# Transposing the row maxima of a causal attention kernel whole, and splitting them into two parts after the transposition

## The chip, the cores and the metric

The kernel runs on one core of a Trainium2 chip. The time is the device time of one execution in microseconds (us); three executions of the kernel before took 1031.73, 1032.0 and 1033.17 us (median 1032.0).

A core has five engines with an instruction stream of their own: PE (TensorE, matrix products; a weight load and a matmul are separate instructions), DVE (VectorE), ACT (ScalarE), POOL (GpSimd) and SP (SyncE, which here only issues DMAs). They wait for each other by semaphores. Matrix products are written to PSUM banks; all other tiles are in SBUF.

## The reference

Token ids are split into two codes, embedded, projected and put through tanh. The result `h` (32 rows of 512 tokens with 64 channels) goes through causal attention and a linear layer:

```
x   = integers below 262137, shape (32, 512)
h   = tanh(concat(emb1[x // 128], emb2[x % 128]) @ W.T + b)
y   = layernorm(h)                                   # over the 64 channels
q, k, v = y @ Wq, y @ Wk, y @ Wv                     # 8 heads of 32
wei = q k^T / sqrt(32) + slope[head] * (s - t)       # s <= t, -inf otherwise
h   = h + softmax(wei) v, heads joined, @ Wo + bo
h   = h + layernorm(h) @ weight.T + bias
```

All of it is float32.

## The kernel before, in words

The batch has 32 rows; a row is one sequence of 512 tokens with 8 heads. The heads form two groups of four. Scores of one group are made in 10 PSUM banks of 128x512 (causal blocks alone, packed as 512, 384+128 and 256+256 columns), so a row has 20 steps, one bank each: steps 0 to 9 are group 0, steps 10 to 19 group 1.

The scores are computed twice. First PE multiplies the keys and queries that lie in `stack` (98 contraction rows: three parts of q and k, and two rows for the position bias) into `m_bank` (`max_scores`, L901), and DVE takes the causal row maxima out of it (`maxima`, L724: one instruction for a block and a short one that reads the accumulated maximum) into `row_max`. A group has 16 maxima for each of 128 partitions (4 heads, 4 blocks of 128 tokens). They are negated and split in two parts whose sum keeps the precision (`split_max`: L735 the high part, L738 the rest), transposed by PE (L991) to 2x16 partitions of 128, copied by ACT out of the PSUM bank (`copy_max_rows`, L569) and written by one DMA as rows 98 and 99 of `stack` (`load_max_rows`, L393). The second product (`weight_scores`, L919) then contracts over 100 rows and gives scores minus maximum in `s_bank`; ACT takes the exponential (L536), POOL adds up the tails of the sums (L343, L346, L349), and PE multiplies with the values (L936).

The order of each engine's instructions is written out by hand. Each engine has a table of jobs with a step and a name (`PE_JOBS`, `ACT_JOBS`, `DVE_JOBS`, `POOL_JOBS`): a job at step 21 belongs to step 1 of the row after, one at a step that ends in .5 comes behind that step's own bank. In one step PE does `max_scores` of the step, `weight_scores` of the row that is 16 steps behind (`LAG`), and its jobs; DVE does its jobs at the step, `maxima` of the step, then the jobs at .5; ACT does the jobs at the step, the exponential of the bank that is 16 steps behind, then the jobs at .5. So the second product of a group 0 begins in step 16 of the same row and that of a group 1 in step 6 of the next. The jobs named `max` are those above: DVE at 10 and 20, PE at 11 and 21, ACT at 12.5 and 22. `max_scores` of a step waits until DVE has taken the maxima of two steps before (two `m_bank`s).

Over the rows (`over_rows`): rows 0 to 3 and the last ones are written out, rows 4 to 29 are a hardware loop (L279) with two rows in its body, which every engine goes through on its own. So 12 times each engine's stream jumps back to the start of the body. On DVE the first thing in the body is `split_max` of group 1 of the row before.

SP's stream holds, for each row, 24 DMAs for `stack` (L404: q and k parts), the two of `load_max_rows` and one for the output (L415), all issued one after the other.

`b_bank` is a PSUM bank that several jobs use in turn, among them the transposition of the maxima, a part of the q and k products (L970, L971) and the transposition of the linear layer's input (L1012). L754 is a DVE instruction that reads a PSUM bank and an SBUF tile (as the new one does), L814 the DVE job after step 12, L473 and L462 are POOL's sum for the residual and its causal masking of `probs`.

Of the kernel before, what the change touches and what calls it, by code (L numbers as in the profile page):

```python
# [13 lines left out]
P = 128  # L31
# [35 lines left out]
            (-16, "qk", 1), (-13.5, "qk", 2), (-9, "qk", 3), (12.5, "max", 0), (14, "v", 0), (17, "v", 1),  # L67
# [3 lines left out]
            (-14.5, "qk", 1), (-12.5, "qk", 2), (-8.5, "qk", 3), (10, "max", 0), (20, "max", 1),  # L71
# [23 lines left out]
def build(nc, x, emb1, emb2, tok_w, tok_b, wq, wk, wv, wo, bo, ffn_w, ffn_b, out):  # L95
# [3 lines left out]
    with ExitStack() as ctx:  # L99
# [37 lines left out]
        row_max = [sb(f"row_max{g}", [P, HG, T]) for g in range(GROUPS)]  # L137
        unused = sb("unused", [P, 2, SEQ], BF16)
        nm_parts = [sb(f"nm_parts{g}", [P, 2, HG, T], F32R) for g in range(GROUPS)]
        nm_rows = [sb(f"nm_rows{g}", [2 * HG * T, P], F32R) for g in range(GROUPS)]  # L140
# [10 lines left out]
        tab_rest = sb("tab_rest", [P, 2, 2, C])  # L151

# [8 lines left out]
        tok = probs[:, 0, 1, 0, 0:P].bitcast(I32)  # L161
        tok_code = probs[:, 0, 1, 1, 0:2 * P].bitcast(I32).rearrange("p (e n) -> p e n", e=2)
# [48 lines left out]
        nm_split = sem("nm_split")  # L211
# [144 lines left out]
        def _(sp):  # L356
# [32 lines left out]
            def load_max_rows(row, d, g):  # L389
                if row.has(d):  # L390
                    n = row.b + d
                    sp.wait_ge(nm_row, 2 * n + g + 1)
                    sp.dma_start(stack[row.par(d)][ALIBI_ROWS:ALL_ROWS, 0, g * HG:(g + 1) * HG, :].bitcast(F32),  # L393
                                 nm_rows[g][:].bitcast(F32)).then_inc(nm_loaded[g], 16)
# [36 lines left out]
        def _(pool):  # L431
# [17 lines left out]
            step(pool.memset(ones[:], 1.0))  # L449
            assert count[0] == CONST_STEPS  # L450

# [62 lines left out]
        def _(act):  # L514
# [49 lines left out]
            def copy_max_rows(row, d, g):  # L564
                if row.has(d):
                    n = row.b + d
                    await_count(act, nm_loaded[g], 16 * n)
                    act.wait_ge(nmt_ready, 2 * n + g + 1)
                    act.copy(nm_rows[g][:], bank_of("max", g)[0:2 * HG * T, 0:P]).then_inc(nm_row, 1)  # L569
# [70 lines left out]
            work = {"rsqrt1": rsqrt_first, "x": x_high, "qk": qk_high, "v": copy_values, "max": copy_max_rows,  # L640
# [21 lines left out]
        def _(dve):  # L662
# [51 lines left out]
            def maxima(row, r):  # L714
                if not row.has(0):
                    return
                g, idx = divmod(r, UNIT_BANKS)
                half, k = divmod(idx, PAIR_BANKS)
                src = m_bank[r % 2]
                dve.wait_ge(m_ready, STEPS * row.b + r + 1)  # L720
                hold(dve)

                for hh, extent, col in bank_blocks(k):
                    ins = dve.tensor_tensor_reduce(out=unused[:, r % 2, col:col + extent * P],  # L724
                                                   in0=src[:, col:col + extent * P], in1=causal[:, SEQ - extent * P:SEQ],
                                                   scale=1.0, scalar=MASKED, op0=ALU.add, op1=ALU.max,
                                                   accum_out=row_max[g][:, 2 * half + hh, extent - 1:extent])
                ins.then_inc(m_used, 1)

            def split_max(row, d, g):  # L730
                if row.has(d):
                    n = row.b + d
                    await_count(dve, nmt_ready, 2 * (n - 1) + g + 1)
                    dve.wait_ge(m_used, STEPS * n + UNIT_BANKS * (g + 1))
                    dve.tensor_scalar(nm_parts[g][:, 0, :, :], row_max[g][:], -1.0, None,  # L735
                                      ALU.mult).then_inc(nm_high, 1)
                    dve.wait_ge(nm_high, 2 * n + g + 1)
                    dve.scalar_tensor_tensor(out=nm_parts[g][:, 1, :, :], in0=row_max[g][:], scalar=-1.0,  # L738
                                             in1=nm_parts[g][:, 0, :, :].bitcast(F32), op0=ALU.mult,
                                             op1=ALU.subtract).then_inc(nm_split, 1)  # L740
# [95 lines left out]
            work = {"tails": last_tails, "shift1": shift_first, "shift2": shift_second, "bn1": first_statistics, "moments1": first_moments, "x": x_low, "qk": qk_low, "max": split_max, "norm": normalise,  # L836
# [26 lines left out]
        def _(pe):  # L863
# [41 lines left out]
            def weight_scores(row, r):  # L905
# [8 lines left out]
                if idx == 0:  # L914
                    pe.wait_ge(nm_loaded[g], 16 * (n + 1))
# [134 lines left out]
CONST_STEPS = 7  # L1050
# [26 lines left out]
```

## Time and profile before

| | |
|---|---|
| median of the three executions | 1032.0 us |
| profiled execution: span from its first to its last instruction | 1029.3 us |
| PE busy | 903.5 us (88%) |
| PE weight loads busy (beside PE) | 637.8 us (62%) |
| DVE busy | 765.0 us (74%) |
| ACT busy | 699.9 us (68%) |
| POOL busy | 692.7 us (67%) |
| time of the chain that ended last: PE, issue, DVE, ACT | 71%, 10%, 8%, 5% |

The profiled execution has no time of its own beside its span; 2.7 us of the median lie outside it. "Issue" in the chain and behind an arrow is time in which an engine waited for nothing that the profile shows. SPq, DVEq and the like are the sequencer of the engine named. A row of the timeline gives the start in us, the duration, engine, line, operation, out<-in, and in brackets the engine's idle time before it with what ended it. A busy time counts an instruction from its start to its end, and a PE clock (PEclk) of 1.00 is the full speed.

### The profile page before, as it was taken

How to read it: one execution, taken by the hardware profiler on the slowest of the kernel's cores; microseconds unless marked ns; L12 is line 12 of the kernel's file. 1: busy time of each engine (PE TensorE's matmuls, PEld its weight loads, DVE VectorE, ACT ScalarE, POOL GpSimd, SP SyncE). 2: the span in 40 equal slices, each digit the busy share in tenths (PEclk: the TensorE clock that was granted, in tenths of full speed). 3: DMA queues.
4: the chain of work that ended last, by engine and by line, in shares of the span. 5: the costliest groups of instructions: out<-in, count | busy, mean ns of one | idle time of the engine just before them, and what ended most of it. 6: DMA issues, size and time to landing. Idle time of an engine off the chain costs nothing.

```text
span 1029.3 us, 27039 instructions
## 1 busy us (share of the span) xinstructions
PE 903.5 (88%) x7495; PEld 637.8 (62%) x7495; DVE 765.0 (74%) x3072; ACT 699.9 (68%) x1540; POOL 692.7 (67%) x839
## 2 busy tenths in 40 slices
PE   2768999989989898998989898998989899899985
PEld 2656666656656565666657566665656566566653
DVE  3448888868778686877868687886868778688762
ACT  3335787867857576875758677675868767577673
POOL 7003888876858587785868678585868858588850
PEclk8867999999989898998989899898989989899997
DMA  5636555555535454552545455354545535455400
GB/s 189 214 83 144 135 125 124 126 119 119 123 79 129 92 124 111 128 124 69 129 102 124 100 129 128 74 124 103 124 95 129 129 77 123 109 124 115 99 8 11
DMA packets 84776, 116.18 MB, mean 113 GB/s; under 512 B 30852, under 2 KB 34500, under 8 KB 83908
## 3 DMA queue, kind: packets, MB, share of 16 engines
q1 hardware_dynamic: 84680, 115.25, 47.6%
q14 instruction: 79, 0.65, 0.2%
q8 instruction: 17, 0.28, 0.1%
HBM read 9.09 MB, written 4.26 MB: 13 GB/s over the span
## 4 chain that ended last, share of the span: by engine, by line
PE 71%; issue 10%; DVE 8%; ACT 5%; SPq 2%; DMA 2%; DVEq 1%; ACTq 0%; POOL 0%; POOLq 0%
PE m_bank L901 18%; PE o_bank L936 15%; PE s_bank L919 14%; PE l_bank L949 6%; PE b_bank L1002 5%; DVE unused L724 3%; PE a_bank L981 3%; PE b_bank L1021 3%; ACT log_sum L576 2%; ACT probs L536 2%; PE a_bank L970 2%; PE a_bank L971 2%; DVE nm_parts L738 2%; SPq L404 1%; PE b_bank L1012 1%
## 5 line engine op out<-in xcount | busy, mean ns | idle before, releaser
L724 DVE CUSTOM_DVE_ANT_0 unused<-m_bank,causal 128x512 bf16<-128x512 f32 (+3 forms) x1024 | 457.2, 484 | 127.6 <-PE m_bank L901 105.7
L536 ACT ACTIVATE probs<-s_bank 128x512 f32<-128x512 f32 x640 | 370.4, 597 | 101.6 <-PE s_bank L919 98.4
L462 POOL TENSOR_SCALAR_AFFINE_SELECT probs<-probs 128x640 f32<-128x640 f32 (+2 forms) x384 | 173.0, 482 | 281.2 <-ACT probs L536 280.9
L901 PE MATMUL m_bank<-stack 98*128 98x512 f32 (+3 forms) x1024 | 313.8, 369 | 26.7 <-DVE row_max L724 18.1
L919 PE MATMUL s_bank<-stack 100*128 100x512 f32 (+3 forms) x1024 | 279.1, 335 | 20.4 <-ACT probs L536 20.3
L901 PEld LDWEIGHTS m_bank<-stack 98*128 98x128 f32 x1024 | 181.8, 198 | 172.8 <-DVE row_max L724 76.8
L343 POOL TENSOR_TENSOR tail<-probs 128x768 f32<-128x768 f32 x124 | 227.1, 1832 | 10.3
L919 PEld LDWEIGHTS s_bank<-stack 100*128 100x128 f32 x1024 | 189.6, 197 | 45.4 <-issue 18.2
L936 PE MATMUL o_bank<-probs,values 128*32 128x512 f32 (+3 forms) x2048 | 197.7, 460 | 2.1 <-DVE mixed L767 2.1
L346 POOL TENSOR_TENSOR tail<-tail,probs 128x512 f32<-128x512 f32 x124 | 159.0, 1282 | 9.7
L349 POOL TENSOR_TENSOR tail<-tail,probs 128x256 f32<-128x256 f32 x124 | 90.7, 731 | 9.7
L724 DVE DVE_READ_ACCUMULATOR2_ANT row_max<- 128x1 f32 x1024 | 83.8, 82 | 0.0
L551 ACT ACTIVATE nat<-a_bank 128x512 fp32r<-128x512 f32 x64 | 38.1, 595 | 55.6 <-PE a_bank L971 55.4
L936 PEld LDWEIGHTS o_bank<-probs,values 128*32 128x32 f32 x2048 | 44.6, 111 | 37.8 <-issue 13.1
L1002 PE MATMUL b_bank<-wo_sb,mixed 128*128 128x64 f32 x512 | 62.3, 275 | 2.3 <-DVE mixed L767 2.3
L754 DVE SCALAR_TENSOR_TENSOR nat<-a_bank,nat 128x512 fp32r<-128x512 f32 x64 | 44.1, 689 | 24.1 <-ACT nat L551 24.1
L1002 PEld LDWEIGHTS b_bank<-wo_sb,mixed 128*128 128x128 f32 x512 | 59.6, 192 | 3.0 <-issue 3.0
L735 DVE TENSOR_SCALAR nm_parts<-row_max 128x16 fp32r<-128x16 f32 x64 | 30.9, 482 | 37.4 <-issue 34.8
L576 ACT ACTIVATE log_sum<-l_bank 128x512 f32<-128x512 f32 x64 | 38.6, 603 | 26.6 <-PE l_bank L949 26.6
L949 PE MATMUL l_bank<-tail,ones 128*32 128x384 f32 x512 | 54.3, 497 | 0.0
L612 ACT ACTIVATE x<-h_all,shift,rstd 128x128 f32 (+1 forms) x128 | 52.8, 502 | 0.5 <-DVE shift L821 0.5
L991 PE MATMUL b_bank<-ident,nm_parts 128*32 128x128 f32 x64 | 18.2, 284 | 39.0 <-DVE nm_parts L738 39.0
(104 smaller groups left out, 1146.6 us busy)
## 6 DMA issues: line engine op xcount, KB each, us to landing
stack<-nat SPq DMA_DIRECT2D x768, 128.0 KB, 2.3
stack<-codes_scratch SPq DMA_DIRECT2D x3, 2048.0 KB, 9.7
out_dram<-out_sb SPq DMA_DIRECT2D x32, 128.0 KB, 2.2
probs<-codes_scratch SPq DMA_DIRECT2D x4, 256.0 KB, 6.7
probs<-codes_scratch SPq DMA_DIRECT2D x1, 1024.0 KB, 11.8
stack<-nm_rows SPq DMA_DIRECT2D x64, 16.0 KB
probs<-in_L_attn_Wq_dram SPq DMA_DIRECT2D x2, 64.0 KB, 4.4
probs<-in_L_attn_Wk_dram SPq DMA_DIRECT2D x2, 64.0 KB, 3.7
```

The source lines that it names most:

```text
L343: eng.tensor_tensor(sums, banks[:, 0:3:2, P:4 * P], banks[:, 1:4:2, 0:3 * P], ALU.add).then_inc(tail_two, 1)
L346: eng.tensor_tensor(sums[:, :, P:3 * P], sums[:, :, P:3 * P], banks[:, 4, :].rearrange("p (h s) -> p h s", h=2), ALU.add).then_inc(tail_th ...
L349: eng.tensor_tensor(sums[:, :, 2 * P:3 * P], sums[:, :, 2 * P:3 * P], banks[:, 1:4:2, 3 * P:4 * P], ALU.add).then_inc(tail_done, 1)
L462: ins = pool.affine_select(out=part, in_=part, compare_op=ALU.is_ge, fill=0.0, base=0, pattern=[[0, width], [1, P]], channel_multiplier=-1)
L536: act.activation(probs[:, g, half, k, :], s_bank[idx % 2][:], ACT.Exp).then_inc(exp_done, 1)
L576: act.activation(log_sum[:], l_bank[:], ACT.Ln).then_inc(sum_log, 1)
L724: ins = dve.tensor_tensor_reduce(out=unused[:, r % 2, col:col + extent * P], in0=src[:, col:col + extent * P], in1=causal[:, SEQ - extent ...
L901: ins = pe.matmul(dst[:, col:col + extent * P], st[0:ALIBI_ROWS, 0, head, diag:diag + P], st[0:ALIBI_ROWS, 1, head, 0:extent * P], start=T ...
L919: ins = pe.matmul(dst[:, col:col + extent * P], st[0:ALL_ROWS, 1, head, first:first + P], st[0:ALL_ROWS, 0, head, first:SEQ], start=True, ...
L936: ins = pe.matmul(o_bank[hh * D:(hh + 1) * D, i * P:SEQ], values[row.par(d)][:, i, g * HG + hh, :], probs[:, g, hh // 2, k, col:col + SEQ ...
L949: ins = pe.matmul(l_bank[hh * D:(hh + 1) * D, first:last], ones[:], weights, start=True, stop=True, skip_group_check=True)
L1002: ins = pe.matmul(bank_of("y")[:, t * C:(t + 1) * C], mixed[g][:, t * P:(t + 1) * P], wo_sb[:, g, :], start=(g == 0), stop=(g == GROUPS - 1))
```

## The change

The high part of the negated maxima is no longer made before the transposition. `row_max` becomes a tile of 128x128, of which the first 16 columns hold the maxima as before and the others stay zero (two memsets on POOL at the start). PE transposes the whole tile to a 128x128 part of `b_bank` as soon as DVE has taken the group's last maxima. ACT then negates the first 16 partitions of the bank into `nm_hi` (`max_high`), and DVE computes the rest from the bank and `nm_hi` into `nm_lo` (`max_low`). Each of them is 16x128. They go into `stack` by two DMAs of one contraction row each, both behind DVE's signal; `weight_scores` waits for both. The jobs' steps become: DVE 12.5 and 22, ACT 12 and 22, PE 11 and 21 as before. A wait on the transposition of the row before is added ahead of the first maxima of a group; `tab_rest`, a tile used only in the setup, now lies in `probs`.

```diff
-ACT_JOBS = [... (12.5, "max", 0), (14, "v", 0), (17, "v", 1), (22, "max", 1), ...
+ACT_JOBS = [... (12, "max", 0), (14, "v", 0), (17, "v", 1), (22, "max", 1), ...
-DVE_JOBS = [... (10, "max", 0), (20, "max", 1), ...
+DVE_JOBS = [... (12.5, "max", 0), (22, "max", 1), ...
...
-        row_max = [sb(f"row_max{g}", [P, HG, T]) for g in range(GROUPS)]
+        row_max = [sb(f"row_max{g}", [P, P]) for g in range(GROUPS)]
-        nm_parts = [sb(f"nm_parts{g}", [P, 2, HG, T], F32R) for g in range(GROUPS)]
-        nm_rows = [sb(f"nm_rows{g}", [2 * HG * T, P], F32R) for g in range(GROUPS)]
+        nm_hi = [sb(f"nm_hi{g}", [HG * T, P], F32R) for g in range(GROUPS)]
+        nm_lo = [sb(f"nm_lo{g}", [HG * T, P], F32R) for g in range(GROUPS)]
...
                     sp.wait_ge(nm_row, 2 * n + g + 1)
-                    sp.dma_start(stack[row.par(d)][ALIBI_ROWS:ALL_ROWS, 0, g * HG:(g + 1) * HG, :].bitcast(F32),
-                                 nm_rows[g][:].bitcast(F32)).then_inc(nm_loaded[g], 16)
+                    for at, part in ((ALIBI_ROWS, nm_hi[g]), (ALIBI_ROWS + 1, nm_lo[g])):
+                        sp.dma_start(stack[row.par(d)][at:at + 1, 0, g * HG:(g + 1) * HG, :].bitcast(F32),
+                                     part[:].bitcast(F32)).then_inc(nm_loaded[g], 16)
...
+            for g in range(GROUPS):
+                step(pool.memset(row_max[g][:], 0.0))
...
-            def copy_max_rows(row, d, g):
+            def max_high(row, d, g):
-                    await_count(act, nm_loaded[g], 16 * n)
+                    await_count(act, nm_loaded[g], 32 * n)
                     act.wait_ge(nmt_ready, 2 * n + g + 1)
-                    act.copy(nm_rows[g][:], bank_of("max", g)[0:2 * HG * T, 0:P]).then_inc(nm_row, 1)
+                    act.mul(nm_hi[g][:], bank_of("max", g)[0:HG * T, 0:P], -1.0).then_inc(nm_high, 1)
...
+                if idx == 0:
+                    await_count(dve, nmt_ready, 2 * (row.b - 1) + g + 1)
                 dve.wait_ge(m_ready, STEPS * row.b + r + 1)
...
-            def split_max(row, d, g):
+            def max_low(row, d, g):
                 if row.has(d):
                     n = row.b + d
-                    await_count(dve, nmt_ready, 2 * (n - 1) + g + 1)
-                    dve.wait_ge(m_used, STEPS * n + UNIT_BANKS * (g + 1))
-                    dve.tensor_scalar(nm_parts[g][:, 0, :, :], row_max[g][:], -1.0, None,
-                                      ALU.mult).then_inc(nm_high, 1)
                     dve.wait_ge(nm_high, 2 * n + g + 1)
-                    dve.scalar_tensor_tensor(out=nm_parts[g][:, 1, :, :], in0=row_max[g][:], scalar=-1.0,
-                                             in1=nm_parts[g][:, 0, :, :].bitcast(F32), op0=ALU.mult,
-                                             op1=ALU.subtract).then_inc(nm_split, 1)
+                    dve.scalar_tensor_tensor(out=nm_lo[g][:], in0=bank_of("max", g)[0:HG * T, 0:P], scalar=-1.0,
+                                             in1=nm_hi[g][:].bitcast(F32), op0=ALU.mult,
+                                             op1=ALU.subtract).then_inc(nm_row, 1)
...
                 if idx == 0:
-                    pe.wait_ge(nm_loaded[g], 16 * (n + 1))
+                    pe.wait_ge(nm_loaded[g], 32 * (n + 1))
...
-                    pe.wait_ge(nm_split, 2 * n + g + 1)
-                    pe.transpose(bank_of("max", g)[0:2 * HG * T, 0:P],
-                                 nm_parts[g][:].bitcast(F32).rearrange("p a h t -> p (a h t)"),
-                                 ident[:]).then_inc(nmt_ready, 1)
+                    pe.wait_ge(m_used, STEPS * n + UNIT_BANKS * (g + 1))
+                    pe.transpose(bank_of("max", g)[:, 0:P], row_max[g][:], ident[:]).then_inc(nmt_ready, 1)
```

The instructions of DVE at the head of the loop's body before, from the last maxima of a row (group 1) to the first of the next row; L279 is the loop itself (L260 in the changed file), ISA rows without operands are register operations or waits, an ISA row with `unused` is the maxima instruction.

```order
L724 ISA row_max1 128x1
L279 UNCONDITIONAL_BRANCH
L279 ISA
L734 ISA [waits nmt_ready]
L735 TENSOR_SCALAR nm_parts1<-row_max1 128x16 [waits m_used]
L737 ISA
L738 SCALAR_TENSOR_TENSOR nm_parts1<-row_max1,nm_parts1 128x16 [waits nm_high]
L720 ISA
L724 ISA unused,row_max0<-m_bank0,causal 128x512 [waits m_ready]
L724 ISA row_max0 128x1
```

The same place now:

```order
L260 UNCONDITIONAL_BRANCH
L260 ISA
L706 ISA [waits nmt_ready]
L710 ISA unused,row_max0<-m_bank0,causal 128x512 [waits m_ready]
L710 ISA row_max0 128x1
L706 REGISTER_ALU
L710 ISA unused,row_max0<-m_bank1,causal 128x384 [waits m_ready]
L729 REGISTER_ALU
L730 TENSOR_TENSOR xs1<-a_bank,xs1 64x512 [waits xh_done]
L720 REGISTER_ALU
L721 SCALAR_TENSOR_TENSOR nm_lo1<-b_bank,nm_hi1 16x128 [waits nm_high]
```

The two instructions on the maxima are gone from the head of the body, the first maxima of the row stand third, and one instruction on the transposed maxima stands behind the maxima of the second step and `x_low`. Counted in the compiled programs, DVE has 571 instructions ahead of the body and 315 in it before, and 559 and 307 now.

DVE in steps 10 to 12 of a row before; `nm_parts0` and `row_max0` belong to group 0, the rows with `row_max1` are the maxima of group 1's first steps (step 12 is the second 128x512).

```order
L268 REGISTER_ALU
L735 TENSOR_SCALAR nm_parts0<-row_max0 128x16 [waits m_used,nmt_ready]
L737 ISA
L738 SCALAR_TENSOR_TENSOR nm_parts0<-row_max0,nm_parts0 128x16 [waits nm_high]
L720 REGISTER_ALU
L724 ISA unused,row_max1<-m_bank0,causal 128x512 [waits m_ready]
L724 ISA row_max1 128x1
L821 SCALAR_TENSOR_TENSOR shift2<-mv2,rstd2 128x4 [waits rstd2_done,x2_ready]
```

Step 12 now:

```order
L787 BN_STATS bn1<-h_all 128x6
L706 REGISTER_ALU
L710 ISA unused,row_max1<-m_bank0,causal 128x512 [waits m_ready]
L710 ISA row_max1 128x1
L720 ISA
L721 SCALAR_TENSOR_TENSOR nm_lo0<-b_bank,nm_hi0 16x128 [waits nm_high]
L793 REGISTER_ALU
L797 BN_AGGR mv1<-bn1 128x2 [waits bn1_done,rstd1_done]
```

Group 0's work on the maxima has left step 10, ahead of the transposition, and its second half stands behind the maxima of step 12. On SP the one DMA L393 of a group has become two (L375, `nm_hi` and `nm_lo`) that follow each other.

## Rows read from the trace of the kernel before

**Rows 1.** The page's busy times by engine and its chain by engine

```profile
PE 903.5 (88%) x7495; PEld 637.8 (62%) x7495; DVE 765.0 (74%) x3072; ACT 699.9 (68%) x1540; POOL 692.7 (67%) x839
...
PE 71%; issue 10%; DVE 8%; ACT 5%; SPq 2%; DMA 2%; DVEq 1%; ACTq 0%; POOL 0%; POOLq 0%
```

**Rows 2.** Stretches: busy time of each engine (instructions), PE clock, DMA share, GB/s

```profile
301.30:327.80 26.50, 25.70 (x214) 18.17 (x210) 22.70 (x96) 21.15 (x47) 21.58 (x26) 1.00 0.55 126
327.80:361.50 33.70, 28.88 (x214) 20.08 (x210) 23.61 (x97) 21.36 (x47) 21.39 (x26) 0.90 0.43 99
346.60:353.40 6.80, 6.73 (x34) 4.76 (x38) 4.35 (x18) 2.16 (x4) 0.69 (x1) 0.50 0.01 2
...
995.70:1003.00 7.30, 6.26 (x55) 4.19 (x59) 3.75 (x14) 4.01 (x9) 1.78 (x4) 1.00 0.01 2
```

**Rows 3.** Waits: engine, tile and line <- what ended it: total, times, longest

```profile
PE b_bank L991 <- DVE nm_parts L738: 39.0, 14, 3.5
...
DVE nm_parts L735 <- issue: 34.8, 12, 3.0
...
DVE unused L724 <- issue: 10.1, 12, 2.2
```

**Rows 4.** Timeline of one turn of the loop, PE, DVE and POOL

```profile
341.63 0.45 PE L919 MATMUL s_bank<-stack 100*128 100x512 f32 x1
...
343.30 0.17 DVE L735 TENSOR_SCALAR nm_parts<-row_max 128x16 fp32r<-128x16 f32 x1 [2.91 <-issue]
343.35 1.80 POOL L343 TENSOR_TENSOR tail<-probs 128x768 f32<-128x768 f32 x1
343.51 1.67 DVE L738 SCALAR_TENSOR_TENSOR nm_parts<-row_max,nm_parts 128x16 fp32r<-128x16 f32 x1
...
345.33 0.27 PE L991 MATMUL b_bank<-ident,nm_parts 128*32 128x128 f32 x1 [3.25 <-DVE nm_parts L738]
...
345.92 0.69 DVE L724 CUSTOM_DVE_ANT_0 unused<-m_bank,causal 128x512 bf16<-128x512 f32 x1 [0.74 <-issue]
...
346.67 0.80 PE L901 MATMUL m_bank<-stack 98*128 98x512 f32 x1 [1.07 <-DVE row_max L724]
```

**Rows 5.** Timeline of the first turn of the loop, DVE

```profile
223.87 0.29 DVE L735 TENSOR_SCALAR nm_parts<-row_max 128x16 fp32r<-128x16 f32 x1 [2.61 <-issue]
224.20 0.18 DVE L738 SCALAR_TENSOR_TENSOR nm_parts<-row_max,nm_parts 128x16 fp32r<-128x16 f32 x1
226.53 0.69 DVE L724 CUSTOM_DVE_ANT_0 unused<-m_bank,causal 128x512 bf16<-128x512 f32 x1 [2.16 <-issue]
```

**Rows 6.** DMA queues in the stretch 340 to 349: packets, MB, share

```profile
q14 instruction: 3, 0.02, 0.7%
```

**Rows 7.** Timeline, group 0, steps 10 to 16: ACT, SP, DVE, PE

```profile
304.25 0.24 ACT L569 CAST nm_rows<-b_bank 32x128 fp32r<-32x128 f32 x1
...
304.52 0.65 SPq L393 DMA_DIRECT2D stack<-nm_rows  x1
...
304.86 0.67 DVE L724 CUSTOM_DVE_ANT_0 unused<-m_bank,causal 128x512 bf16<-128x512 f32 x1
...
308.22 0.19 PEld L919 LDWEIGHTS s_bank<-stack 100*128 100x128 f32 x1
```

**Rows 8.** All instructions of L754: duration in ns, min/median/max

```profile
L754 DVE SCALAR_TENSOR_TENSOR nat<-a_bank,nat x64: 684/690/693, 36.8 to 947.7; 128x512 fp32r<-128x512 f32 x64
```

**Rows 9.** All issues of L393: duration in ns, min/median/max

```profile
L393 SPq DMA_DIRECT2D stack<-nm_rows x64: 616/656/697, 84.3 to 991.6; - x64
```

**Rows 10.** L404's DMAs: from issue to landing in us

```profile
DMA to landing us min/median/max: 2.3/2.3/4.3
```

**Rows 11.** Timeline at a row's start without a turn, DVE and PE

```profile
314.03 0.49 DVE L735 TENSOR_SCALAR nm_parts<-row_max 128x16 fp32r<-128x16 f32 x1
...
315.87 0.50 PE L901 MATMUL m_bank<-stack 98*128 98x512 f32 x1 [0.15 <-DVE row_max L724]
```

More of the change, by code:

```diff
@@ L66 @@
 ACT_JOBS = [(-26, "rsqrt1", 0), (-21.5, "apply1", 0), (-21.5, "apply1", 1), (-19.5, "x", 0), (-17, "qk", 0),
-            (-16, "qk", 1), (-13.5, "qk", 2), (-9, "qk", 3), (12.5, "max", 0), (14, "v", 0), (17, "v", 1),
+            (-16, "qk", 1), (-13.5, "qk", 2), (-9, "qk", 3), (12, "max", 0), (14, "v", 0), (17, "v", 1),
             (22, "max", 1), (35.5, "log", 0), (35.5, "norm", 0), (44, "log", 1), (44, "norm", 1),
@@ L70 @@
 DVE_JOBS = [(-28, "bn1", 0), (-27, "moments1", 0), (-25, "shift1", 0), (-18.5, "x", 0), (-16.5, "qk", 0),
-            (-14.5, "qk", 1), (-12.5, "qk", 2), (-8.5, "qk", 3), (10, "max", 0), (20, "max", 1),
+            (-14.5, "qk", 1), (-12.5, "qk", 2), (-8.5, "qk", 3), (12.5, "max", 0), (22, "max", 1),
             (22.5, "tails", 0), (26.5, "tails", 1), (31.5, "tails", 2), (37.5, "norm", 0), (38, "tails", 3),
@@ L150, in build @@
         tabs = sb("tabs", [P, 2, 3, C], BF16)
-        tab_rest = sb("tab_rest", [P, 2, 2, C])
         stage = probs[:, 0, 0, 0:2, :].rearrange("p a c -> p (a c)")[:, 0:3 * H * D]
@@ L161, in build @@
         tok = probs[:, 0, 1, 0, 0:P].bitcast(I32)
+        tab_rest = probs[:, 0, 1, 0, 2 * P:4 * P].rearrange("p (e k c) -> p e k c", e=2, k=2)
         tok_code = probs[:, 0, 1, 1, 0:2 * P].bitcast(I32).rearrange("p (e n) -> p e n", e=2)
@@ L210, in build @@
         nm_high = sem("nm_high")
-        nm_split = sem("nm_split")
         nmt_ready = sem("nmt_ready")
@@ L638, in copy_out @@
                     act.copy(out_sb[:], bank_of("fo")[:, 0:T * C].rearrange("p (t c) -> p t c", t=T)).then_inc(out_ready, 1)
-            work = {"rsqrt1": rsqrt_first, "x": x_high, "qk": qk_high, "v": copy_values, "max": copy_max_rows,
+            work = {"rsqrt1": rsqrt_first, "x": x_high, "qk": qk_high, "v": copy_values, "max": max_high,
                     "log": log_sums, "norm": invert_sums, "rsqrt2": rsqrt_second, "apply1": first_layernorm, "apply2": second_layernorm, "ft": copy_ffn_in, "fo": copy_out}
@@ L726, in maxima @@
                                                    scale=1.0, scalar=MASKED, op0=ALU.add, op1=ALU.max,
-                                                   accum_out=row_max[g][:, 2 * half + hh, extent - 1:extent])
+                                                   accum_out=row_max[g][:, (2 * half + hh) * T + extent - 1:
+                                                                         (2 * half + hh) * T + extent])
                 ins.then_inc(m_used, 1)
-            def split_max(row, d, g):
+            def max_low(row, d, g):
                 if row.has(d):
                     n = row.b + d
-                    await_count(dve, nmt_ready, 2 * (n - 1) + g + 1)
-                    dve.wait_ge(m_used, STEPS * n + UNIT_BANKS * (g + 1))
-                    dve.tensor_scalar(nm_parts[g][:, 0, :, :], row_max[g][:], -1.0, None,
-                                      ALU.mult).then_inc(nm_high, 1)
                     dve.wait_ge(nm_high, 2 * n + g + 1)
-                    dve.scalar_tensor_tensor(out=nm_parts[g][:, 1, :, :], in0=row_max[g][:], scalar=-1.0,
-                                             in1=nm_parts[g][:, 0, :, :].bitcast(F32), op0=ALU.mult,
-                                             op1=ALU.subtract).then_inc(nm_split, 1)
+                    dve.scalar_tensor_tensor(out=nm_lo[g][:], in0=bank_of("max", g)[0:HG * T, 0:P], scalar=-1.0,
+                                             in1=nm_hi[g][:].bitcast(F32), op0=ALU.mult,
+                                             op1=ALU.subtract).then_inc(nm_row, 1)
             def x_low(row, d, _):
@@ L834, in last_tails @@
                     add_tails(dve, LAST, pair)
-            work = {"tails": last_tails, "shift1": shift_first, "shift2": shift_second, "bn1": first_statistics, "moments1": first_moments, "x": x_low, "qk": qk_low, "max": split_max, "norm": normalise,
+            work = {"tails": last_tails, "shift1": shift_first, "shift2": shift_second, "bn1": first_statistics, "moments1": first_moments, "x": x_low, "qk": qk_low, "max": max_low, "norm": normalise,
                     "y": residual, "bn2": second_statistics, "moments2": second_moments}
@@ L1049 @@
 LOADS = 6 + 4
-CONST_STEPS = 7
+CONST_STEPS = 7 + GROUPS
 BIAS_STEPS = CONST_STEPS + 2 + 4 + 2 * H + 2 + 2 * H
```

## The prediction

> **What bounds the kernel now.** I read the page first, then stretches of the loop, the sums of waits, and the timeline at the places where the waits lie. PE is busy for 903.5 us of 1029.3 and carries 71% of the chain that ended last; "issue", time in which an engine waits for nothing that the profile shows, carries 10% [rows 1]. So what counts is when PE stands still or runs slowly.
>
> The stretches tell where. From one L735 to the next, a row inside the loop's body takes 26.50 us, with PE busy for 25.70 of them at full clock. A row that spans the jump back takes 33.70 us, and the granted clock is 0.90 [rows 2]. The jump costs 33.70 − 26.50 = 7.2 us, and there are 12 of it: 86 us of the span. The timeline of one jump shows its parts [rows 4]. PE ends its last matmul at 341.63 + 0.45 = 342.08. DVE then idles 2.91 us for "issue" before L735, the second instruction on the maxima (L738) takes 1.67 us beside POOL's L343, and L724 follows only at 345.92. PE does one transposition in between and goes on at 346.67, when DVE has taken the first maxima. So PE lost 346.67 − 342.08 − 0.27 = 4.3 us. After that the clock is 0.50 from 346.60 to 353.40, that is 1.2 instead of 2.4 GHz [rows 2]. The rest of the 7.2 us, 2.9 us, is what this clock costs. Sums over all jumps: L735 waits 12 times for issue, 34.8 us together; L724 12 times, 10.1 us; and PE's transposition waits 39.0 us for L738 [rows 3].
>
> **The change at the jump.** Is it POOL that holds up DVE, or something in DVE's own stream? The first jump tells: there L735 and L738 take 0.29 and 0.18 us, nothing holds them, and yet L724 starts only at 226.53, after 2.16 us of issue [rows 5]. From L735 to L724 it is 226.53 − 223.87 = 2.66 us, and in the other jump 345.92 − 343.30 = 2.62 us with L738 slow. So DVE's stream stops twice at every jump, for 2.6 to 2.9 us each, always between the same two instructions, the second time right behind L738; POOL's part is covered by it. A queue of instruction transfers moves 3 packets in that stretch [rows 6]. I read this as code being loaded: the jump needs the block at the start of the body, and five instructions later the stream enters the next block.
>
> The Trainium skill (Runtime: NRT & Kernel Launch, section Instruction fetch mechanics) says that a stream is refilled in blocks of 256 instructions, in sequence, and that a jump out of the window of two blocks has to load its target first. The trace agrees with the first stop. By the same page a step to the next block in sequence is mostly hidden; these 2.16 us contradict that where only five instructions stand before it. If the page held here, L724 would be late only for the time from L735 to the end of L738, 345.18 − 343.30 = 1.9 us, and the change would give 12 x 1.9 = 23 us at the jumps instead of the 30 below.
>
> The change takes 571 − 559 = 12 instructions out of DVE's stream ahead of the body. If the border between blocks stays where it is in the stream, 5 + 12 = 17 instructions of the body lie before it instead of five. In the new order these hold the maxima of steps 0 and 1 and `x_low`, up to the new `max_low`. The first stop stays (the jump is still out of reach), the second then falls behind work that PE does not need at once. L724 can start some 0.15 us after the first stop, at 343.30 + 0.15 = 343.45, where it now starts at 345.92. PE, which went on 0.75 us after that start (346.67 − 345.92), goes on at 344.2: 2.5 us earlier. The second block is asked for when it was before, so it has come by about 345.7, when the two maxima (about 1.7 us, by the rows in step 0 and 1) and `x_low` are nearly done. The transposition no longer waits for DVE. Gain: 12 x 2.5 = 30 us. Bounds: 0 if the second stop goes along with the instructions, 12 x 4.3 = 52 us if PE would not stop at all. I take 30.
>
> **The clock.** PE would then stand still for 4.3 − 2.5 = 1.8 us instead of 4.3. In the tail of the run, where PE is busy for 6.26 of 7.30 us with two gaps, the clock stays at 1.00 [rows 2]; behind the gaps of 4.3 us it fell each time. 1.8 us lies nearer to the first. What may go is 12 x 2.9 = 35 us; the bounds are 0 and 35. I take half, 17 us, since no row shows a gap of this size inside the dense part, and since some DVE work is late there too.
>
> **The change in steps 10 to 16.** This is what the change costs. Before, DVE's two instructions stood at step 10, ACT's copy started at 304.25, and the DMA was issued at 304.52 [rows 7]. Now `max_high` runs on ACT (the same 0.24 us, a little earlier, ahead of an exponential that has slack), and `max_low` stands on DVE behind the maxima of step 12, which end at 304.86 + 0.67 = 305.53. Its duration is not in the trace. The same kind of instruction, with one operand in PSUM, takes 0.69 us for 512 elements of a partition [rows 8]; with 128 elements it is shorter by at most 384 elements, some 0.4 us. I take 0.29, bounds 0.17 (L738 without POOL beside it, [rows 5]) and 0.69. So DVE signals at 305.83. SP issues the first DMA then, and the second 0.66 us later [rows 9], at 306.5. The DMAs of L404 land 2.3 us after their issue [rows 10], so the second row is there at 308.8. PE's first weight load for it now starts at 308.22 [rows 7]: a new stop of about 0.6 us, in each of the 32 rows, on the engine that bounds. 32 x 0.6 = +19 us. Bounds: 0 (half the bytes, a shorter landing, PE itself a little late) and 32 x 1.2 = 38 us (`max_low` at 0.69, a landing 0.2 longer). DVE's other work in steps 12 and 13 is 0.3 us later, which its wait for PE before step 14 hides. SP's next issue, L404, comes at 308.23, after both, so nothing is queued behind.
>
> For group 1 the same chain is issued at about 317 and 317.7 and lands by 320; its first user is step 6 of the row, past 321. That is hidden.
>
> **The rest.** At a row's start without a jump DVE no longer has L735 and L738 (314.03 and on, about 1.1 us until L724) ahead of the first maxima; PE waited 0.15 us there [rows 11]. 20 such rows give −3 us. PE's whole transposition costs what it did, and its weight load of 128 columns instead of 32 about 0.1 us, hidden beside matmuls in most rows; the memsets on POOL at the start lie beside the loading of the tables. +0.5 us.
>
> **Sum.** −30 − 17 + 19 − 3 + 0.5 = −30.5. The span goes from 1029.3 to 998.8; the median lies 1032.0 − 1029.3 = 2.7 us above the span, so 1001.5, say 1002 us.
>
> **Rivals.**
> The clock falls at every jump all the same: the 17 us don't come, 1018.5 us. For it: the idle stretch is not gone, only shortened, and what follows is held up by `x_low`. Against it: the gaps in the tail. Chance 0.25.
> The clock never falls: 17 us more, 984 us. Chance 0.18.
> Slower than before: the second stop is not tied to a place in the stream but comes with the first instructions after the jump, whichever they are, or the border lies otherwise. Then the first maxima wait for both loads, as L724 does now; PE gains nothing, the clock falls as before, and the DMA of one more row costs its 19 us: 1032 + 19 − 3 + 0.5 = 1048.5 us. It decides from the point at which the second block must be there before L710 can run. For it: at both jumps shown the first maxima came 2.6 to 2.7 us after the first instruction. Against it: this was so whether L738 took 0.18 or 1.67 us, so it was no instruction's own time. Chance 0.14; a part of this is the milder case in which the border falls between the first and the second maxima.
> Neither half does anything, because the new stop on the DMA eats what the jump gives: −30 − 3 + 33 = 0, with 1.0 us for each row: 1032 us. Chance 0.04.
> By the skill's rule of the two blocks, a body that fits into the window would not load at all at the jump. With 307 instructions it spans three blocks, so this should not be; it would give 86 us in place of 47, thus 1002 − 39 = 963 us. Chance 0.03.
>
> **Range and chances.** The forecast itself (the clock holds at some jumps, 993 to 1011 us) has 0.36. Faster by over 0.2% (2 us, about what a measurement of this kernel can tell from no change): 0.36 + 0.25 + 0.18 + 0.03 = 0.82; the same 0.04; slower 0.14. From 982 to 1034 us 0.83 is held; the slower rival and the one without any load are left out.
>
> **What would show it.** Right: at each jump one stop of DVE for issue before L710 and none before PE's next matmul but about 0.9 us of DVE's work; PE's idle stretch there 1.8 us; PE's weight load for a group 0 waiting some 0.6 us for `nm_lo`'s DMA, 32 times; the row inside the body near 27 us. The stretch after the jump shows PEclk 1.00 or 0.50, which decides between the first three cases. Wrong: a second stop before L710; no wait on `nm_lo`; or transfers that hold up something else, such as the stack of the next row.

## The result, and the profile after

The changed kernel takes 985.1 us (median of four, 981.7 to 987.0) against 1031.9 us: a ratio of 0.9535, with a 95% interval of 0.9509 to 0.956. The forecast was 1002 us, 982 to 1034. The kernel became faster by 47 us, 16 more than forecast. The profiled execution shown here has a span of 980.0 us; it is the fastest of the four.

The page's busy times and its chain, which answer to [rows 1]:

```profile
PE 884.5 (90%) x7495; PEld 634.8 (65%) x7495; DVE 718.8 (73%) x3008; ACT 696.5 (71%) x1540; POOL 695.6 (71%) x841
...
PE 77%; issue 8%; ACT 5%; SPq 3%; DVE 3%; DMA 3%; DVEq 1%; ACTq 0%
```

DVE's share of the chain falls from 8% to 3%, the time in which nothing is seen to be waited for (issue) from 10% to 8%; PE is still the engine that bounds.

One jump of the loop (PE, DVE and POOL, the timeline), which answers to [rows 4]:

```profile
388.59 0.45 PE L902 MATMUL s_bank<-stack 100*128 100x512 f32 x1
...
388.87 0.27 PE L974 MATMUL b_bank<-ident,row_max 128*128 128x128 f32 x1
...
390.32 1.81 POOL L324 TENSOR_TENSOR tail<-probs 128x768 f32<-128x768 f32 x1
390.45 0.69 DVE L710 CUSTOM_DVE_ANT_0 unused<-m_bank,causal 128x512 bf16<-128x512 f32 x1 [3.10 <-issue]
...
391.07 0.55 DVE L710 CUSTOM_DVE_ANT_0 unused<-m_bank,causal 128x384 bf16<-128x384 f32 x1
...
391.20 0.50 PE L884 MATMUL m_bank<-stack 98*128 98x512 f32 x1 [2.06 <-DVE row_max L710]
```

DVE still stops for 3.10 us, but once: the first maxima run right behind it, and the second maxima follow without a gap. PE's transposition no longer waits for DVE, and PE stands still for 2.06 us where it stood still for 4.3. At the other eleven jumps it is 2.02 to 2.13 us.

Stretches from one first maxima of group 1 to the next row's, so with the row's start in the middle as in [rows 2]: one row without a jump and three with one (columns as there, the clock is the third number from the end):

```profile
292.30:318.30 26.00, 25.36 (x212) 18.23 (x212) 21.49 (x92) 21.00 (x48) 21.54 (x25) 1.00 0.56 128
318.30:349.30 31.00, 28.44 (x212) 19.95 (x211) 21.63 (x92) 21.16 (x48) 21.48 (x25) 0.89 0.47 107
375.30:404.90 29.60, 27.05 (x211) 18.87 (x210) 21.52 (x92) 21.09 (x47) 21.34 (x25) 0.94 0.49 110
431.20:459.60 28.40, 25.79 (x212) 18.22 (x212) 21.42 (x92) 21.29 (x48) 21.51 (x25) 1.00 0.52 117
```

A jump costs 31.00 − 26.00 = 5.0, 3.6 or 2.4 us, where the one of [rows 2] cost 7.2. The stop is nearly the same at all of them; they differ in the clock. It falls to 0.50 for some 6.8 us behind three of the twelve jumps, for some 3.4 us behind three, and not at all behind six; in the kernel before it fell for some 6 to 7 us behind all twelve. And a row without a jump is shorter as well, 26.00 instead of 26.50 us, which the prediction had the other way.

The new DMA, as the line's own view and the sums of waits give it (its time to landing in us, then waits as in [rows 3]):

```profile
DMA to landing us min/median/max: 1.8/1.8/3.2
```

```profile
PEld s_bank L902 <- DMA stack<-nm_lo: 2.8, 3, 1.3
...
PE s_bank L902 <- DMA stack<-nm_lo: 1.0, 2, 0.7
```

The forecast had PE waiting 32 times for the low part, 19 us. Its weight load waited three times, 2.8 us in all, and the matmul itself twice, 1.0 us.

### The profile page after: what moved, and what is told of

Its sections match the earlier page's. It is cut to its first block, busy times and chain, and to the rows that moved or that the text cites. A ratio compares the mean times of both kernels' runs of the same rounds, so it can differ in the third digit from the quotient of the medians.

```text
span 980.0 us, 27018 instructions
## 1 busy us (share of the span) xinstructions
PE 884.5 (90%) x7495; PEld 634.8 (65%) x7495; DVE 718.8 (73%) x3008; ACT 696.5 (71%) x1540; POOL 695.6 (71%) x841
## 4 chain that ended last, share of the span: by engine, by line
PE 77%; issue 8%; ACT 5%; SPq 3%; DVE 3%; DMA 3%; DVEq 1%; ACTq 0%
PE m_bank L884 18%; PE o_bank L919 17%; PE s_bank L902 16%; PE b_bank L983 6%; PE l_bank L932 6%; PE a_bank L964 3%; PE b_bank L1002 3%; SPq L386 2%; ACT log_sum L560 2%; ACT probs L520 2%; PE a_bank L953 2%; PE a_bank L954 2%; DVE unused L710 1%; PE b_bank L993 1%; PE m_bank L865 1%
## 5 line engine op out<-in xcount | busy, mean ns | idle before, releaser
L884 PE MATMUL m_bank<-stack 98*128 98x512 f32 (+3 forms) x1024 | 309.1, 364 | 35.8 <-DVE row_max L710 29.0
L884 PEld LDWEIGHTS m_bank<-stack 98*128 98x128 f32 x1024 | 179.0, 195 | 173.1 <-issue 79.1
L902 PEld LDWEIGHTS s_bank<-stack 100*128 100x128 f32 x1024 | 187.1, 194 | 46.8 <-issue 17.2
L919 PE MATMUL o_bank<-probs,values 128*32 128x512 f32 (+3 forms) x2048 | 194.0, 452 | 2.4 <-DVE mixed L750 2.4
L983 PE MATMUL b_bank<-wo_sb,mixed 128*128 128x64 f32 x512 | 65.4, 283 | 2.3 <-DVE mixed L750 2.3
L983 PEld LDWEIGHTS b_bank<-wo_sb,mixed 128*128 128x128 f32 x512 | 62.6, 200 | 3.0 <-issue 3.0
L573 ACT ACTIVATE logv<-mv,eps 128x4 f32<-128x4 f32 x64 | 18.6, 291 | 45.4 <-DVE mv L776 42.1
L750 DVE TENSOR_TENSOR mixed<-o_bank,inv_sum 128x512 f32<-128x512 f32 x64 | 43.7, 684 | 5.6 <-ACT inv_sum L568 5.6
```

The source lines that it names most:

```text
L884: ins = pe.matmul(dst[:, col:col + extent * P], st[0:ALIBI_ROWS, 0, head, diag:diag + P], st[0:ALIBI_ROWS, 1, head, 0:extent * P], start=T ...
L902: ins = pe.matmul(dst[:, col:col + extent * P], st[0:ALL_ROWS, 1, head, first:first + P], st[0:ALL_ROWS, 0, head, first:SEQ], start=True, ...
L919: ins = pe.matmul(o_bank[hh * D:(hh + 1) * D, i * P:SEQ], values[row.par(d)][:, i, g * HG + hh, :], probs[:, g, hh // 2, k, col:col + SEQ ...
L983: ins = pe.matmul(bank_of("y")[:, t * C:(t + 1) * C], mixed[g][:, t * P:(t + 1) * P], wo_sb[:, g, :], start=(g == 0), stop=(g == GROUPS - 1))
```

## Experiments

All times are medians; the kernel before took 1032.2 to 1032.6 us beside them.

### Where does the border between code blocks lie, and is there one?

Theory A is the prediction's: a block of DVE's code ends a few instructions into the body, and the second stop lies there. Theory B gives the gain at the jump only to the two instructions that are gone from the head of the body. Two kernels move the border back in the changed kernel, one moves it forward in the kernel before, and neither changes any work.

```diff
             for b in range(4):
                 iteration(Row(b, b % 2, False))
+            if eng.engine == mybir.EngineType.DVE:
+                for _ in range(12):          # 15 in the second kernel
+                    hold(eng)                # one semaphore increment
             with eng.Fori(2, BATCH // 2 - 1) as pair:
```

> The changed kernel with 12 semaphore increments on DVE just ahead of the loop, so that its body starts at the instruction count of before (571) and, if code comes in blocks, five instructions of the body lie before the border again. Theory A (a border between code blocks stops DVE a second time at each jump): the first maxima still run at once (they are instructions 4 and 5 now), the second maxima come 2.6 us after the first instruction, so PE's next-but-one score product is late by 1 to 1.5 us at each of 12 jumps and the clock falls more often: 997 to 1015 us. Theory B (the gain at the jump comes only from DVE's two instructions, held up by POOL, being gone from the head of the body): no change, 985 us.

> The same with 15 increments, so that only two instructions of the body lie before the border and the first maxima lie behind it. Theory A: DVE stops twice before the first maxima, PE's idle stretch at the jump grows from 2.1 to about 4.6 us, the clock falls at all 12 jumps: 985 + 12 x 2.5 + about 20 for the clock, 1018 to 1037 us. Theory B: no change, 985 us.

And in the kernel before (`maxima`):

```diff
                 dve.wait_ge(m_ready, STEPS * row.b + r + 1)
-                hold(dve)
+                if not (is_row(row.b, 1) and r < 12):
+                    hold(dve)
```

> The kernel before with 12 DVE instructions fewer ahead of the loop (the increments that stand behind 12 of the waits of row 1), so that 17 instructions of the body lie before the border, and nothing else changed. Theory A: the second stop is gone, but the first maxima still stand behind the two instructions on the maxima, of which one is held up beside POOL until 345.2 us in the jump shown: they start 0.7 us earlier at 11 jumps and 2.2 us at the first: 1032 - 10 = 1022 us, 1015 to 1026. A rival that gives the border alone the whole gain at the jump: 990 to 1000 us. Theory B: no change, 1032 us.

| instructions of the body ahead of the border | kernel before | changed kernel |
|---|---|---|
| 17 | 1012.1 | 985.1 |
| 5 | 1031.9 | 1010.4 |
| 2 | | 1027.7 |

Twelve semaphore increments outside the loop cost 25 us, fifteen cost 43 us, and taking twelve out of the kernel before saves 20. The two slower kernels lie in theory A's ranges, and theory B is refuted. The stop is where the count puts it. With five instructions ahead of the border (the timeline of DVE and PE at a jump) it comes between the first and the second maxima:

```profile
401.13 0.69 DVE L713 CUSTOM_DVE_ANT_0 unused<-m_bank,causal 128x512 bf16<-128x512 f32 x1 [3.15 <-issue]
...
403.56 0.56 DVE L713 CUSTOM_DVE_ANT_0 unused<-m_bank,causal 128x384 bf16<-128x384 f32 x1 [1.74 <-issue]
...
404.40 0.80 PE L887 MATMUL m_bank<-stack 98*128 98x384 f32 x2 [1.21 <-DVE row_max L713]
```

PE's first stop is as in the changed kernel, and a second of 1.21 us follows; the clock now falls behind all twelve jumps. The Trainium skill (Runtime: NRT & Kernel Launch, section Instruction fetch mechanics) has the code fetched in blocks in sequence, and the step to the next mostly hidden. A border that stays at one count of the stream agrees with the blocks. Behind a jump the step is hidden in these runs where 17 instructions stand ahead of the border, and not where five do. In a stream without jumps it is hidden throughout: with DVE's stream written out (the kernel before, in the next experiment) all of DVE's waits for issue are

```profile
DVE unused L728 <- issue: 0.6, 2, 0.4
```

(In the changed kernel written out the profile puts 41.3 us to issue, in 63 waits of mostly 0.66 us that stand right ahead of the first maxima of a group, so at a place in the work and not at a count of instructions; what ends them is not shown.) That the stops are code being fetched is supported by the queue of instruction transfers. At the jump of [rows 4] it moves one packet between 341.0 and 341.5 and one between 343.5 and 344.0, each some 2 us ahead of the end of a stop (343.30 and 345.92). Over the whole run it moves 79 packets, and 42 when DVE alone is written out (the kernel before, and the same written out):

```profile
q14 instruction: 79, 0.65, 0.2%
```

```profile
q14 instruction: 42, 0.34, 0.1%
```

With two instructions ahead of the border, both stops come before the first maxima and look like one:

```profile
406.66 0.69 DVE L713 CUSTOM_DVE_ANT_0 unused<-m_bank,causal 128x512 bf16<-128x512 f32 x1 [5.50 <-issue]
...
407.42 0.73 PE L887 MATMUL m_bank<-stack 98*128 98x512 f32 x1 [4.47 <-DVE row_max L713]
```

The kernel before with the border moved gave 20 us and not the 10 expected. Its jump shows why the stop itself gave little (DVE and PE):

```profile
395.84 1.66 DVE L739 SCALAR_TENSOR_TENSOR nm_parts<-row_max,nm_parts 128x16 fp32r<-128x16 f32 x1
397.42 0.68 DVE L725 CUSTOM_DVE_ANT_0 unused<-m_bank,causal 128x512 bf16<-128x512 f32 x1
...
398.16 0.50 PE L902 MATMUL m_bank<-stack 98*128 98x512 f32 x1 [0.25 <-DVE row_max L725]
```

The second stop is gone, but L739 beside POOL still takes 1.66 us, and the first maxima are only some 0.7 us earlier. The rest lies in the clock; the two stretches behind this jump:

```profile
398.60:401.90 3.30, 3.30 (x17) 2.07 (x16) 2.37 (x9) 0.60 (x1) 0.94 (x2) 0.53 0.03 7
401.90:408.00 6.10, 5.61 (x45) 4.20 (x44) 4.66 (x16) 5.28 (x10) 1.36 (x3) 0.98 0.10 22
```

The clock is back after some 3.4 us here, and not after the 6.8 us of [rows 2]. So it is behind eight of the twelve jumps of this kernel; behind three it falls for some 6.8 us, behind the first not at all. That was not in the expectation. Priced by the changed kernel's rows (31.00 − 28.40 = 2.6 us for a long fall, 1.2 us for a short one) the falls cost 17 us here and 31 in the kernel before; with the 10 us expected of the stop this estimate gives 24 us for the 20 measured.

### What do the jumps cost in all, and what does the change give without them?

DVE alone is written out for all rows; the other engines keep their loop.

```diff
         def over_rows(eng, iteration):
+            if eng.engine == mybir.EngineType.DVE:
+                for b in range(BATCH + 2):
+                    iteration(Row(b, b % 2, False))
+                return
```

Of the changed kernel:

> The changed kernel with DVE's stream written out for all 34 rows, without a jump; the other engines keep their loop. If the jump's price is DVE's alone (both theories), a pair of rows takes what two rows inside the body take, 52.1 us instead of 55.5 on average: 985 - 12 x 3.4 = 944 us, 938 to 952. A rival: another engine's jump stands behind DVE's and stops PE as well, or the long stream stops at every border: 960 to 985 us.

Of the kernel before:

> The kernel before with DVE's stream written out for all 34 rows, without a jump; the other engines keep their loop. The difference to the changed kernel in the same form (940.9 us) is what the change gives or costs outside the jumps. A row inside the body takes 26.5 us in the kernel before and 26.05 in the changed one. Theory A (the change also makes each row shorter, by taking DVE's two instructions from the place ahead of the first maxima): 940.9 + 32 x 0.45 - 3 for the slower first rows, 952 us, 948 to 956. Rival (the prediction's own sum: 0.6 us more for each row by the DMA, 0.15 less at the row's start): 930 us.

They took 940.9 and 952.0 us, both as expected. DVE's jumps therefore cost 1032.2 − 952.0 = 80 us in the kernel before and 985.1 − 940.9 = 44 us in the changed one, and the jumps of the other engines are not what PE waits for. Of the change's 47 us, 36 belong to the jumps and 11 to the rows. The interval of each ratio is about 3 us to either side, so these two parts are known to some 5 us. Twenty rows of each in one stretch (before first, changed second):

```profile
276.95:806.04 529.09, 513.86 (x4203) 362.51 (x4201) 454.13 (x1882) 424.08 (x941) 430.61 (x501) 1.00 0.55 125
```

```profile
274.02:795.14 521.12, 509.33 (x4202) 364.71 (x4201) 429.58 (x1840) 421.58 (x940) 430.79 (x501) 1.00 0.56 127
```

That is 26.45 and 26.06 us for a row, at full clock in both, and about what a row without a jump took in the loop (26.50 and 26.00).

### Why is a row shorter?

My theory was that DVE's two instructions no longer stand ahead of the first maxima of the next group. In the kernel before, DVE written out, I put them behind these maxima, and in a second kernel put PE's transposition a step later as well.

```diff
-DVE_JOBS = [... (10, "max", 0), (20, "max", 1), ...
+DVE_JOBS = [... (10.5, "max", 0), (20.5, "max", 1), ...
 # the second kernel, in addition:
-PE_JOBS = [... (11, "max", 0), ... (21, "max", 1), ...
+PE_JOBS = [... (12, "max", 0), ... (22, "max", 1), ...
-ACT_JOBS = [... (12.5, "max", 0), ... (22, "max", 1), ...
+ACT_JOBS = [... (13, "max", 0), ... (22.5, "max", 1), ...
```

> The same, and DVE's two instructions on the maxima stand at 10.5 and 20.5, behind the first maxima of the next group, instead of ahead of them at 10 and 20. Theory A (what a row gains is that nothing stands ahead of the first maxima): most of the 11 us are gained by this alone, 941 to 945 us. Rival (it is the work itself, two instructions with a wait between them and POOL beside them, wherever they stand): 949 to 953 us, as the run before; the transposition comes 0.7 us later here and could cost PE some of it.

> The kernel before with DVE written out, DVE's two instructions behind the first maxima (10.5 and 20.5) as in the run that took 957 us, and PE's transposition one step later as well (12 and 22, ACT's copy half a step later), so that PE doesn't come to it before the two are done. If a row gains because neither the first maxima nor the transposition stands behind DVE's two instructions, the waits of PE on the row maxima and on the split are both gone: 941 to 946 us. If the one step costs more than it gives (the DMA of group 0 is then just in time), 950 to 960.

The first took 957.2 us, worse than the 952.0 it started from and outside what either theory gave. The sums of waits of the kernel it started from:

```profile
PE m_bank L905 <- DVE row_max L728: 9.0, 35, 0.9
...
PEld b_bank L995 <- issue: 2.4, 5, 1.2
...
PE b_bank L995 <- DVE nm_parts L742: 1.2, 2, 0.9
```

And with the two instructions behind the maxima:

```profile
PEld b_bank L995 <- issue: 17.9, 37, 1.4
PEld b_bank L995 <- DVE nm_parts L742: 8.5, 26, 0.3
PE b_bank L995 <- DVE nm_parts L742: 3.3, 5, 1.1
PE m_bank L905 <- DVE row_max L728: 3.3, 7, 0.9
```

PE's wait for the maxima falls from 9.0 to 3.3 us, as thought, but PE now comes to the transposition before the split is done. One wait is exchanged for another. In the second kernel the wait for the split is gone (0.3 us are left), but PE's wait for the maxima is back, at another step of the row:

```profile
PE m_bank L905 <- DVE row_max L728: 8.8, 40, 0.6
```

It took 948.5 us, with an interval of its ratio from 0.9143 to 0.9205 (944 to 950.5 us). The kernel that it is compared with has 0.9195 to 0.9262 (949 to 956 us), so by the times the gain is hardly clear of the noise. Twenty rows of it:

```profile
274.81:799.31 524.50, 509.56 (x4202) 362.87 (x4201) 435.88 (x1880) 422.61 (x940) 430.74 (x501) 1.00 0.55 127
```

26.22 us for a row: 0.23 of the 0.39 us between the two kernels. By the medians it is 952.0 − 948.5 = 3.5 of 11 us. So taking the two instructions out of the way of the maxima and the transposition gives between a third and 0.6 of the rows' gain. The expectation that both waits of PE would be gone is refuted, and neither 941 to 946 us nor the rival's 950 to 960 was met. What the rest is, I have not separated: why a row is shorter is shown in part. In the changed kernel the two instructions themselves are gone, and DVE is busy for 429.58 instead of 435.88 us.

### Is the new DMA just in time?

```diff
-for at, part in ((ALIBI_ROWS, nm_hi[g]), (ALIBI_ROWS + 1, nm_lo[g])):
+for at, part, lo, hi in ((ALIBI_ROWS, nm_hi[g], 0, 2), (ALIBI_ROWS, nm_hi[g], 2, HG),
+                         (ALIBI_ROWS + 1, nm_lo[g], 0, HG)):
```

> The changed kernel with DVE written out (940.9 us), and the high part's DMA split in two by heads, so that the low part's DMA is issued as the third, 0.6 us later. In the trace of the changed kernel the low part lands 1.8 us after its issue, at 298.43, and PE's first use is at 298.51. If the row is there just in time, as these numbers say, nearly all of the 0.6 us falls on PE in group 0 of each row: 940.9 + 32 x 0.5 = 957 us, 950 to 961. If there is slack that the trace hides, 941 to 944.

It took 965.0 us, 24 us more, so 0.75 us for each row, and above the expected 950 to 961. The sums of waits, and SP's issues in one row:

```profile
PEld s_bank L907 <- DMA stack<-nm_lo: 30.2, 34, 1.8
PE s_bank L907 <- DMA stack<-nm_lo: 21.4, 32, 1.6
```

```profile
296.31 1.42 SPq L380 DMA_DIRECT2D stack<-nm_hi  x2
...
297.77 0.56 SPq L380 DMA_DIRECT2D stack<-nm_lo  x1
```

PE waits 32 times, once a row, for 21.4 / 32 = 0.67 us. The low part is issued 297.77 − 296.31 = 1.46 us behind the first DMA and not 0.61, so 0.85 us later and not the expected 0.6; the slack is the difference to 0.67, some 0.2 us. The place that the prediction named for the wait is the right one; in the changed kernel the low part is only there some 0.6 us earlier than the prediction worked out. The reverse test, both DMAs issued earlier in the written-out kernel:

```diff
-DVE_JOBS = [... (12.5, "max", 0), (22, "max", 1), ...
+DVE_JOBS = [... (12, "max", 0), (22, "max", 1), ...
```

> The changed kernel with DVE written out (940.9 us), and max_low of group 0 at step 12, ahead of that step's maxima, so that both DMAs are issued 0.6 us earlier. Waits of PE for the low part's DMA are 4 us in all in the run with DVE written out; they go, and 0.27 us of DVE work stands ahead of the maxima of step 12, where DVE has no slack in every row: 937 to 942 us. It is also the kernel that should be the shortest of all.

It took 942.0 us (ratio 0.9116, 0.9089 to 0.9143), no different from 940.9 (0.9129, 0.9102 to 0.9156). PE's matmuls wait 0.9 us in all for the low part, and 2.8 us in the kernel that it is compared with. The DMA costs the written-out kernel nothing that can be measured, and in the changed kernel these waits were 1.0 us.

### Is it PE's standing still that lowers the clock?

```diff
                     pe.wait_ge(m_used, STEPS * n + UNIT_BANKS * (g + 1))
+                    if g == 1 and row.looped and row.parity == 0:
+                        for i in range(17):
+                            pe.transpose(bank_of("max", g)[:, P:2 * P], ident[:], ident[:])
                     pe.transpose(bank_of("max", g)[:, 0:P], row_max[g][:], ident[:]).then_inc(nmt_ready, 1)
```

> The changed kernel (loop on all engines) with 17 transpositions of the identity into unused columns of the same bank ahead of the transposition at each jump, so that PE works for about 1.8 of the 2.1 us in which it stands still there. No output depends on them. After some jumps of the changed kernel the clock falls to 0.50 (pairs of rows of 57.1 and 55.9 us) and after others it doesn't (54.3). If PE's idle stretch is what lowers it, every pair takes 54.3 us: 985 - 13 = 972 us, 967 to 977. If the fall has another cause, 985 us or a little more.

It took 971.8 us, as expected. PE's work at a jump and two pairs of rows:

```profile
334.96 2.02 PE L976 MATMUL b_bank<-ident 128*128 128x128 f32 x17
...
337.34 0.50 PE L884 MATMUL m_bank<-stack 98*128 98x512 f32 x1 [0.25 <-DVE row_max L710]
```

```profile
278.60:332.90 54.30, 52.93 (x441) 38.36 (x437) 42.84 (x185) 42.32 (x95) 43.01 (x51) 1.00 0.54 123
332.90:387.30 54.40, 53.01 (x441) 38.37 (x437) 43.01 (x185) 42.39 (x95) 43.08 (x51) 1.00 0.54 123
```

DVE stops as before, but the clock stays at 1.00 behind all twelve jumps. Useless work in the gap is worth 985.1 − 971.8 = 13 us: that is what the clock still costs in the changed kernel. Why the same gap lets the clock fall behind six jumps and not behind the other six stays open.

## Why the prediction was right, and where it was not

**The mechanism at the jump was right.** DVE's stream stopped twice; the border is fixed in the stream; 12 instructions fewer and two instructions out of the way leave one stop ahead of the first maxima, and PE goes on earlier: 2.06 us of idle time forecast as 1.8. The table of the border kernels shows that both halves were needed: the border alone gives 20 us (1012.1), the two instructions' going alone 22 (1010.4, the rows' gain with it), both 47. The slower rival (the second stop comes with whatever runs first) is refuted by the same kernels, since the stop moves with the border; only with two instructions ahead of the border does its case come, 1027.7 us.

**The jump's sum was too large.** 30 us for the stop and 17 for the clock were forecast, 47; measured were 80 − 44 = 36. The prediction took the 7.2 us of one jump for all twelve, but every other jump of the kernel before costs a us less. The row ahead of those in [rows 2]:

```profile
268.51:301.30 32.79, 27.96 (x214) 19.37 (x210) 23.51 (x96) 21.35 (x47) 21.41 (x26) 0.90 0.44 101
```

That is 32.79 − 26.50 = 6.3 us, so a jump cost 6.8 us on the mean, 4.3 by the stop and 2.5 by the clock. The clock then cost 12 x 2.5 = 30 us and not 35; 13 us are left, as the filled gap showed, so it gave back 17, the forecast. The stop alone still costs 28.40 − 26.00 = 2.4 us where the clock doesn't fall, so it gave 12 x 1.9 = 23 us and not 30. By the rows that is 40 us, by the medians 36; the difference is within the 5 us to which the medians tell it.

**The step that failed is the DMA's, +19 us.** It measured about nothing: 1.0 us of waits. The term took the landing time of L404's DMAs, 2.3 us [rows 10], and L393's issue of 0.66 us [rows 9]. The timeline of the changed kernel at a group 0 (DVE, SP, PE), which answers to [rows 7]:

```profile
295.73 0.27 DVE L721 SCALAR_TENSOR_TENSOR nm_lo<-b_bank,nm_hi 16x128 fp32r<-16x128 f32 x1
...
296.02 0.56 SPq L375 DMA_DIRECT2D stack<-nm_hi  x1
296.63 0.59 SPq L375 DMA_DIRECT2D stack<-nm_lo  x1
298.51 0.19 PEld L902 LDWEIGHTS s_bank<-stack 100*128 100x128 f32 x1
```

The estimate of `max_low`, 0.29 us, was right (0.27), and so was the issue (0.61 us apart). But these DMAs land 1.8 us after their issue: the low part is there at 296.63 + 1.8 = 298.43, and PE first needs it at 298.51. 0.5 us in one duration, multiplied by 32 rows on the engine that bounds, is 16 us, and made this the term with the largest error. The bound of 0 in the prediction held.

**The rows' own gain was too small.** −3 us were forecast from the 0.15 us that PE was seen to wait at a row's start; −11 were measured, with the DMA's cost already in it. The visible wait was not all of it: of the 0.50 us between the rows without a jump, 0.34 are PE's busy time, which fell from 25.70 us [rows 2] to 25.36. Why it fell is not shown.

In total the errors went opposite ways (jumps −36 for −47, rows −11 for +16.5), so that it was partly luck that the sum missed by no more than 16.5 us, and the time lay between the forecast and the rival in which the clock never falls (984 us). That this rival has the measured time is chance: the clock does fall behind six of the twelve jumps.

## What to carry to other kernels

Look at the head of a hardware loop in the trace for stops of an engine that wait for nothing, and count the instructions from the jump to the second one: where a code border lies so close behind the jump, moving it by a few instructions outside the loop can pay; here it was worth 20 to 25 us, 2% of the kernel. The loop of the one engine that stops can be written out while the others keep theirs: that took this kernel to 940.9 us, 4.5% below the changed one. Before a stalled operand's cost is multiplied by the rows, take the duration from a transfer of the same shape, or carry both ends through to the forecast.

## What the hardware showed that I had not expected

- The same jump, with the same 2.06 us of PE idle time, was followed by three different stretches at half clock: 6.8 us, 3.4 us or none. By the stretches shown above they cost 2.6, 1.2 and 0 us (31.00, 29.60 and 28.40 us). What decides between them is open. The clock behind three jumps of the changed kernel:

```profile
333.60:340.40 6.80, 6.33 (x30) 4.47 (x34) 4.71 (x18) 2.16 (x4) 3.38 (x3) 0.50 0.11 25
391.60:395.00 3.40, 3.40 (x16) 2.12 (x15) 2.62 (x12) 0.60 (x1) 2.53 (x3) 0.50 0.04 9
445.00:455.00 10.00, 7.38 (x57) 5.30 (x57) 7.89 (x28) 6.13 (x14) 5.90 (x8) 1.00 0.24 53
```

- 17 useless transpositions in PE's idle time made the kernel 13 us faster.
- The jumps of the other engines show no stop that PE waits for: with DVE written out, while PE still jumps (441 matmuls and 437 weight loads in a pair of rows), each of the twenty rows takes 25.8 to 26.7 us, 26.06 on the mean.
